# Router logits of a fused attention and expert kernel, taken by linearity from the first norm and the output product

## The edit

The logits are written as a product of the normalised row with the gate. The second norm's row is (h + o W2 - mean) times a scale, h is the first norm's row over its own scale plus its mean, and a gate from which its column mean is taken (`mean_of`) is blind to any mean of a row. So the logits become (near + far) times the second norm's scale: `near` is the turned first-norm row `xT`, which is in the SBUF as float16 parts for the projections, times the centred gate in float16 parts, times the row's standard deviation; `far` is the product of `oT` with W2 times the centred gate, eight more columns of the output product. Phase 11 on TensorE and ScalarE's copy go; phase 12 computes `near` of the next image. The output product of the middle chunk of rows is made in two pieces over two banks, and all chunks take 128 rows. W2 is turned and multiplied by the gate once, in image 0.

```diff
-GAP = {..., 10: 3, 11: 3, 12: 3}
-WARM = {..., 10: 9, 11: 4, 12: 3}
+GAP = {..., 10: 3, 11: 1, 12: 2}
+WARM = {..., 10: 9, 12: 3}
+MIX = ((0, 2, 0, 0, D + NE), (1, 2, D + NE, 0, P), (1, 3, D + NE, P, D + NE), (2, 3, 0, 0, D + NE))
...
-        w2g = sb("w2g", [P, DH, D])
+        w2g = sb("w2g", [P, DH, D + NE])
+        gate16 = sb("gate16", [P, DH, 2, NE], F16)
...
-        x2T = sb("x2T", [P, DH, 3 * P])
-        xT = x2T[...].bitcast(F16)[...]
+        xT = sb("xT", [P, 2, DH, S], F16)
...
+                def turn_output_weights():          # once, image 0, phase 1
+                    pe.wait_ge(s_v, 4)
+                    ... 4 transposes of w2g into pf
+                def fold_gate():                    # once, image 0, phase 3
+                    pe.wait_ge(c_w2T, 1)
+                    ... 4 products of w2T with gateT into pf
...
                 def mix(i):
                     pe.wait_ge(c_oT, i + 1)
-                    for c, (t0, n) in enumerate(CH):
-                        o, bank = (D * c, 2) if c < 2 else (0, 3)
+                    if i == 0:
+                        pe.wait_ge(c_w2G, 1)
+                    for c, bank, o, d0, d1 in MIX:
+                        t0 = CH[c][0]
                         for hf in range(DH):
-                            last = pe.matmul(pa[0:n, bank, o:o + D], oT[:, hf, t0:t0 + n], w2g[:, hf, :],
+                            last = pe.matmul(pa[:, bank, o:o + d1 - d0], oT[:, hf, t0:t0 + P], w2g[:, hf, d0:d1],
                                              start=hf == 0, stop=hf == DH - 1)
...
-                def route(i):
-                    pe.wait_ge(c_x2T, i + 1)
-                    for c in range(3):
-                        for hf in range(DH):
-                            last = pe.matmul(pa[:, 3, NE * c:NE * (c + 1)], x2T[:, hf, P * c:P * (c + 1)],
-                                             gateT[:, hf, :], start=hf == 0, stop=hf == DH - 1)
-                    last.then_inc(M_RTR, 1)
+                def route_near(i):
+                    pe.wait_ge(c_xT, i + 1)
+                    if i == 0:
+                        pe.wait_ge(c_gate, 4)
+                    else:
+                        pe.wait_ge(c_far, i)
+                    for c, (t0, _) in enumerate(CH):
+                        o = 2 * NE * c
+                        for k, (xp, m) in enumerate(((0, 2 * NE), (1, NE))):
+                            for hf in range(DH):
+                                last = pe.matmul(pa[:, 3, o:o + m], xT[:, xp, hf, t0:t0 + P],
+                                                 gate16[:, hf, :, :].rearrange("p k e -> p (k e)")[:, 0:m],
+                                                 start=k == 0 and hf == 0, stop=k == 1 and hf == DH - 1,
+                                                 skip_group_check=True)
+                    last.then_inc(M_NEAR, 1)
...
                     elif p == 5:
                         pe.wait_ge(c_state, 2 * i + 1)
-                        if i:
-                            pe.wait_ge(c_lg, i)
+                        pe.wait_ge(c_near, i + 1)
...
-                    elif p == 11:
-                        pe.wait_ge(c_xs, i + 1)
-                        turn(xs, pa, 2, True).then_inc(M_X2T, 1)
-                    elif p == 12:
-                        route(i)
+                    elif p == 12 and i + 1 < B:
+                        route_near(i + 1)
...
-                        act.wait_ge(M_X2T, i + 1)
-                        act.copy(x2T[:, :, :], pa[:, 2:4, 0:3 * P]).then_inc(c_x2T, 1)
...
-                    elif p == 12:
-                        dve.wait_ge(M_RTR, i + 1)
-                        dve.tensor_copy(lg[:, :, :, GROUP[i][1]], pa[:, 3, 0:3 * NE].rearrange("p (c e) -> p c e", c=3))\
-                            .then_inc(c_lg, 1)
+                    elif p == 12 and i + 1 < B:
+                        take_near(i + 1)
+                def take_near(i):
+                    dve.scalar_tensor_tensor(std[:, :], va[:, :], ung, rs[:, :], ALU.mult, ALU.mult).then_inc(c_std, 1)
+                    dve.wait_ge(M_NEAR, i + 1)
+                    dve.tensor_reduce(near[:, :, :], pa[:, 3, 0:6 * NE].rearrange("p (c k e) -> p c e k", c=3, k=2),
+                                      AX.X, ALU.add).then_inc(c_std, 1)
+                    dve.wait_ge(c_std, 2 * i + 2)
+                    dve.tensor_tensor(near[:, :, :], near[:, :, :], std[:, :].unsqueeze(2).broadcast_to([P, 3, NE]),
+                                      ALU.mult).then_inc(c_near, 1)
...
                 def post(i):
-                    dve.tensor_tensor(h2[0:HP, i % 2, 0:2, :],
-                                      pa[0:HP, 2, :].rearrange("p (c d) -> p c d", c=2),
-                                      h[0:HP, i % 2, 0:2, :], ALU.add)
+                    dve.tensor_tensor(h2[0:HP, i % 2, 0, :], pa[0:HP, 2, 0:D], h[0:HP, i % 2, 0, :], ALU.add)
+                    dve.tensor_tensor(h2[0:HP, i % 2, 1, :].rearrange("p (b d) -> p b d", b=2),
+                                      pa[0:HP, 2:4, D + NE:D + NE + P],
+                                      h[0:HP, i % 2, 1, :].rearrange("p (b d) -> p b d", b=2), ALU.add)
...
+                    dve.wait_ge(c_near, i + 1)
+                    dve.tensor_tensor(far[:, 1, :], pa[:, 3, D + NE + P:2 * D + 2 * NE - P], near[:, 1, :], ALU.add)
+                    dve.tensor_tensor(far[:, 0:3:2, :], pa[:, 2:4, D:D + NE], near[:, 0:3:2, :], ALU.add)\
+                        .then_inc(c_far, 1)
...
                 def second_norm(i):
...
+                    dve.wait_ge(c_far, i + 1)
+                    dve.tensor_tensor(lg[:, :, :, GROUP[i][1]], far[:, :, :],
+                                      rs2[:, :].unsqueeze(2).broadcast_to([P, 3, NE]), ALU.mult).then_inc(c_lg, 1)
```

More of the change, by code:

```diff
@@ L93 @@
 C_IDX = 3 * P
-GAP = {1: 1, 2: 5, 3: 3, 4: 4, 5: 3, 6: 5, 7: 4, 8: 3, 9: 5, 10: 3, 11: 3, 12: 3}
-WARM = {1: 3, 2: 10, 3: 4, 4: 7, 6: 7, 7: 5, 8: 3, 10: 9, 11: 4, 12: 3}
+GAP = {1: 1, 2: 5, 3: 3, 4: 4, 5: 3, 6: 5, 7: 4, 8: 3, 9: 5, 10: 3, 11: 1, 12: 2}
+WARM = {1: 3, 2: 10, 3: 4, 4: 7, 6: 7, 7: 5, 8: 3, 10: 9, 12: 3}
 GAP_ROUTE = 6
@@ L375, in build @@
         wv = sb("wv", [P, DH, P])
-        w2g = sb("w2g", [P, DH, D])
-        undo = sb("undo", [P, 3])
+        w2g = sb("w2g", [P, DH, D + NE])
+        undo = sb("undo", [P, 4])
         small = sb("small", [NSMALL, P])
@@ L380, in build @@
         gateT = sb("gateT", [P, DH, NE])
-        unq, unw, unth = (undo[:, k:k + 1] for k in range(3))
+        gate16 = sb("gate16", [P, DH, 2, NE], F16)
+        mean_of = sb("mean_of", [P, P])
+        unq, unw, ung, unth = (undo[:, k:k + 1] for k in range(4))
         wsc = sb("wsc", [P, NE, 3])
@@ L419, in build @@
         xs = sb("xs", [P, 3, D])
+        std = sb("std", [P, 3])
+        near = sb("near", [P, 3, NE])
+        far = sb("far", [P, 3, NE])
         lg = sb("lg", [P, 3, NE, G])
@@ L471, in build @@
             .rearrange("p (k h n) -> p k h n", k=NR, h=DH)
-        wT = sc[:, 0, 0:2 * DH, :]
-        aam, aamr, apw, apinv, ascale = (sb("attn_" + n, [P, 2]) for n in ("am", "amr", "pw", "pinv", "scale"))
+        wT, w2T = sc[:, 0, 0:2 * DH, :], sc[:, 1, 0:2 * DH, :]
+        aam, aamr, apw, apinv, ascale = (sb("attn_" + n, [P, 3]) for n in ("am", "amr", "pw", "pinv", "scale"))
         am = sb("am", [P, 2, 4])
@@ L507, in build @@
         n_weights = 16 * (3 + 3 * HPH)
-        names = ("embed", "xT", "q", "gated", "state", "scoresA", "scoresB", "ret", "rows", "rowsT", "w2", "x2T",
-                 "router")
+        names = ("embed", "xT", "q", "gated", "state", "scoresA", "scoresB", "ret", "rows", "rowsT", "w2", "near")
         mm = [sem("mm_" + n) for n in names]
-        (M_EMB, M_XT, M_Q, M_G, M_ST, M_SA, M_SB, M_RET, M_ROW, M_RT, M_W2, M_X2T, M_RTR) = mm
+        (M_EMB, M_XT, M_Q, M_G, M_ST, M_SA, M_SB, M_RET, M_ROW, M_RT, M_W2, M_NEAR) = mm
         m_wT, c_wT, m_fold = sem("mm_wT"), sem("c_wT"), sem("mm_fold")
+        c_gate, m_w2T, c_w2T, m_w2G, c_w2G = (sem(n) for n in ("c_gate", "mm_w2T", "c_w2T", "mm_w2gate", "c_w2gate"))
         c_h, c_st, c_mv, c_rs, c_xh = (sem("c_" + n) for n in ("h", "st", "mv", "rs", "xh"))
@@ L517, in build @@
             sem("c_" + n) for n in ("scA", "scB", "sq", "ss", "rg", "rn", "oT", "h2"))
-        c_st2, c_mv2, c_rs2, c_xs, c_hi, c_lo, c_x2T, c_lg = (
-            sem("c_" + n) for n in ("st2", "mv2", "rs2", "xs", "hi", "lo", "x2T", "lg"))
+        c_st2, c_mv2, c_rs2, c_xs, c_hi, c_lo, c_std, c_near, c_far, c_lg = (
+            sem("c_" + n) for n in ("st2", "mv2", "rs2", "xs", "hi", "lo", "std", "near", "far", "lg"))
         c_soft, c_exp, c_prob, m_pT, c_val, c_top, c_pick, m_iT, c_idx = (
@@ L660, in embed, with turn @@
                     last.then_inc(M_EMB, 1)
-                def turn(src, dst, bank, pad):
+                def turn(src, dst, bank):
                     for hf in range(DH):
-                        for c in range(3):
```

(74 more changed lines are left out.)

6 lines of the change are left out of this document (2 added, 4 removed).

## The computation

```python
h = concatenate([patches(x) @ W_embed + b_embed + pos_embed, txt], axis=1)   # 32 images x (196 + 128) rows x 256
xn = layernorm(h)                                     # first norm
q, k, v = per-head products of xn with Wq, Wk, Wv     # 8 heads of 32
ret = groupnorm((q @ k.T * decay) @ v) * gn_w + gn_b
g = xn @ W1
h = h + (g * sigmoid(g) + ret) @ W2                   # the "output product"
x2 = layernorm(h)                                     # second norm
probs = softmax(x2 @ gate_w.T)                        # router: 8 experts
# each expert takes its 81 most probable rows of each image, and
# h[rows] += prob * (gelu(x2[rows] @ w1[e]) @ w2[e])   (256 -> 1024 -> 256)
```

## Baseline

| | |
|---|---|
| median of three runs | 1936.94 us |
| the profiled execution's own time | 1940.43 us |
| its span | 1938.6 us |
| mean granted TensorE clock, share of full | 0.966 |
| PE busy | 1709.4 us, 88% |
| VectorE busy | 1330.1 us, 69% |
| ScalarE busy | 803.9 us, 41% |
| GpSimd busy | 764.7 us, 39% |
| DMA | 304.65 MB, mean 157 GB/s |

### Profiler output for the unedited kernel

One profiled execution on the slowest core, in us unless ns is written; L12 is line 12 of the kernel. 1 busy time (PEld: TensorE's weight loads), 2 busy tenths in 40 slices (PEclk: granted clock), 3 DMA queues, 4 the chain that ended last, 5 costly groups with the idle time before them and its releaser, 6 DMA issues. The chain is left out here.

```text
span 1938.6 us, 38484 instructions
## 1 busy us (share of the span) xinstructions
PE 1709.4 (88%) x15238; PEld 1319.7 (68%) x15238; DVE 1330.1 (69%) x3307; ACT 803.9 (41%) x1518; POOL 764.7 (39%) x598
## 2 busy tenths in 40 slices
PE   4877777679999999999999999999999999899886
PEld 2554666567776777777767777777776777566675
DVE  3677888977687667876687667867787557754432
ACT  0221434333443344444444444344443445355554
POOL 0101313134441654236433644256423543465454
PEclk9998988879999999999999999999999999899998
DMA  9966687759775887778775887688877875456575
GB/s 130 200 145 105 113 194 171 158 107 197 157 162 132 185 174 151 159 159 162 170 154 117 167 173 163 142 157 182 173 141 151 153 166 154 105 164 170 158 234 134
DMA packets 215470, 304.65 MB, mean 157 GB/s; under 512 B 60642, under 2 KB 189882, under 8 KB 196858
## 3 DMA queue, kind: packets, MB, share of 16 engines
q1 hardware_dynamic: 139186, 123.86, 38.3%
q10 hardware_dynamic: 20552, 135.65, 20.6%
q0 software_dynamic: 55552, 42.68, 14.0%
HBM read 242.52 MB, written 59.41 MB: 156 GB/s over the span
## 5 line engine op out<-in xcount | busy, mean ns | idle before, releaser
L865 PE MATMUL pf<-xin,wr 128*128 128x324 f16 (+1 forms) x3456 | 496.2, 289 | 48.1 <-ACT h1f L1006 43.4
L1501 POOL DMA_INDIRECT out_dram<-y,slout x200 | 349.0, 1745 | 477.5 <-ACT y L1034 343.6
L887 PE MATMUL pf<-h,wr 128*128 128x324 f16 (+1 forms) x3456 | 463.7, 289 | 0.0
L1006 ACT ACTIVATE h1f<-pf,wsc 128x324 f32<-128x324 f32 (+1 forms) x576 | 280.1, 498 | 416.9 <-PE pf L865 383.7
L865 PEld LDWEIGHTS pf<-xin,wr 128*128 128x128 f16 x3456 | 315.3, 99 | 176.1 <-ACT h1f L1006 47.9
L1346 DVE SCALAR_TENSOR_TENSOR h<-h1f,wsc,h 128x648 f16<-128x648 f32 (+1 forms) x288 | 259.4, 904 | 199.9 <-ACT h L1014 195.8
L887 PEld LDWEIGHTS pf<-h,wr 128*128 128x128 f16 x3456 | 314.9, 99 | 108.9 <-issue 3.3
L1486 POOL DMA_INDIRECT xg<-x_split,idx x256 | 280.1, 1094 | 249.9 <-DVE idx L1318 146.9
L658 PE MATMUL pa<-we,xt 128*98 128x256 f32 x768 | 175.9, 386 | 0.0
L1014 ACT ACTIVATE h<-h1f,wsc 128x648 f16<-128x648 f32 (+1 forms) x216 | 167.4, 775 | 7.0
L658 PEld LDWEIGHTS pa<-we,xt 128*98 128x98 f32 x768 | 166.1, 245 | 2.4
(11 more groups left out here) (148 smaller groups left out, 2325.6 us busy)
## 6 DMA issues: line engine op xcount, KB each, us to landing
wr<-w_split ACTq DMA_DIRECT2D x128, 1024.0 KB, 6.9
xt<-in_x_dram SPq DMA_DIRECT2D x160, 196.0 KB, 6.5
xt<-in_x_dram SPq DMA_DIRECT2D x96, 189.0 KB, 11.6
w_split<-wr SPq DMA_DIRECT2D x16, 1024.0 KB, 5.3
raw<-in_L_ffn_w_dram SPq DMA_DIRECT2D x24, 512.0 KB, 7.8
xe<-in_x_dram SPq DMA_DIRECT2D x32, 196.0 KB, 9.1
out_dram<-h SPq DMA_DIRECT2D x32, 196.0 KB
x_split<-xhl SPq DMA_DIRECT2D x32, 196.0 KB
```

What stands on the lines that cost most here:

```text
L865: last = pe.matmul(pf[:, m % 2, 0:n], wr[:, e % 2, 0, wp, o:o + P], xin[:, e % 2, hf, xp, 0:n], start=k == 0, stop=k == 5)
L887: last = pe.matmul(pf[:, 2 + dh, 0:n], wr[:, e % 2, 1, wp, o:o + P], hidden(e)[:, hp, f, :], start=k == 0, stop=k == 3 * FO - 1)
L1006: act.activation(h1f[:, m // 2 % 2, m % 2, 0:n], pf[:, m % 2, 0:n], ACT.Gelu, scale=wsc[:, e % NE, 0:1])\
L1501: pool.indirect_dma_start(out=out_rows, out_offset=bass.IndirectOffsetOnAxis(ap=slout[0:n, g % 2, e % NE, c:c + 1], axis=0), in_=y[0:n, e ...
```

## Forecast, written ahead of the run

The prediction took TensorE, busy 88% of the span, to bound the kernel. Removing 93 us, adding 33 us of products and 16 us of idle time and setup gave 44 us saved, 1893 us; it predicted 1892 us, range 1872 to 1914 us.

## On the chip

The kernel now needs 1.1% less time.

The changed kernel takes 1916.5 us (median of 5 runs, 1915.83 to 1926.15) beside 1938.5 us for the kernel before. The ratio is 0.9893, with a 95% interval of 0.9869 to 0.9916: 22 us faster, half of the 44 us forecast, and 2.5 us above the range. The profiled execution took 1916.5 us, its span is 1913.4 us.

The account below looks back on a forecast made before the run.

Parts of the forecast that it names:

- the 44 us forecast: Whole kernel: 93 us removed, less 33 us of added products and 16 us of new idle time and setup.
- 77 us of products: TensorE: busy time removed, 27.3 us for the second norm's turns and 49.7 us for the float32 gate products.
- 28 us for the new float16 near products: TensorE: 384 added float16 products, 12 an image, each with its own weights; bounds 21 to 50 us, 28 us taken.
- 5 us for the wider output product: TensorE's output product: eight columns more and the middle chunk in two pieces, about 5 us more.
- 54 ns taken as the lowest bound: TensorE's new near products: cost per pass by the float16 transposes, 54.8/1024; the float32 gate passes gave 129 ns.
- what leaves TensorE in the steady state comes off the time nearly in full: Whole kernel: TensorE bounds it, busy 88% of the span, and expert products fill its gaps.
- 12 us of new idle time: TensorE waiting for VectorE's about six small operations an image, 184 ns each, about 35 us in all; 12 us charged.
- 16 us of waits removed: TensorE's idle time before the removed work: 5.9 us before the second norm's turns, 10.0 us before the gate products.
- of the same kind: TensorE's scores: their 4.0 us wait for the logits would be replaced by one of the same kind.
- its slower case: Products at 129 ns (50 us), VectorE's 35 us all idle, filler and setup 15 us more: 1949 us; chance of slower 0.03.
- The setup in image 0: Image 0: making W2 times the gate, where there is no filler, costs 4 us more.
- ScalarE's lost copy: ScalarE: one copy an image fewer may shave a little off TensorE's 43.4 us wait for its activations.

## Afterwards

### Why the prediction was half right

**TensorE's work: right in direction, too careful in size.** The forecast took 77 us of products away and 33 us in: 28 us for the new float16 near products and 5 us for the wider output product. They measured 14.4 and 2.2 us. A near pass costs 14.4/384 = 37.5 ns, below the 54 ns taken as the lowest bound from float16 transposes. With 3.0 us of one-time products in image 0, the lines that the change touches sum to -77.0 + 14.4 + 2.2 + 3.0 = -57.4 us; TensorE's busy time as a whole fell by 51.6 us.

**TensorE's idle time: the step that failed.** The forecast said that what leaves TensorE in the steady state comes off the time nearly in full, and gave 12 us of new idle time to VectorE's small operations. Its idle terms cancelled (16 us of waits removed, 12 and 4 us added); measured, idle time grew by 26.4 us, from 229.2 to 255.6 us. The forecast said that the new operations are in line with those TensorE waits for, but it priced them by their number, at 0.18 us each, and did not look at what stands ahead of them in VectorE's order or what else could stop them there. It took the new wait of the scores to be "of the same kind" as the old one of 4.0 us; it became 41.6 us. This wait has two causes, in different images.

**The main cause.** TensorE was busy 51.6 us less, and that made the kernel faster; about 21 us more, nearly the whole of the 22 us that are missing, were lost because one small VectorE operation on which the scores wait was held by GpSimd. The product of near with the standard deviation, 24 elements a partition, reads only SBUF and normally takes 0.18 us. In images 11, 15, 19, 23 and 27 it took 3.1 us, ending with GpSimd's 2.3 us subtraction, and TensorE stood idle for 2.5 to 2.8 us behind it. With that product alone moved behind the output product, where no score waits for it, the kernel took 1895.5 us instead of 1916.5. With GpSimd's subtraction cut to an eighth of its width and VectorE's order as it was, the product took 0.36 us at most and the kernel 1886.5 us. Before the change the scores waited for a copy of the logits out of PSUM instead, which took 0.20 us at most; in image 11 it was done before the subtraction, which then held an expert operation that the scores do not wait for.

**Each hole cost more than its length.** After the 2.5 us wait the granted clock fell: its mean was 0.65 over the next 4 us, and 0.97 over image 11, where it was 1.00 with the product moved. The same products took 49.5 us busy instead of 47.9, and the image 55.4 us instead of 51.5. Over images 9 to 27 the moved product took 10.1 us off TensorE's idle time and 6.8 us off its busy time.

**The early images: the larger part of the new idle time.** The forecast used one average for the whole run. Shared evenly, 60 us saved (44 of products, 16 of waits) less 12 us lost is 1.5 us an image: 12 us off images 1 to 8 and 28 us off images 9 to 27. Measured were 2.8 us more and 26.5 us less. So the middle came out close to its even share, but by luck: the hold cost 16.9 us there, and without it the middle would have gained 43.4 us. Images 1 to 8 have 18.1 of the 26.4 us of new idle time and 25.1 of the 41.6 us that the scores wait for near, and 24.8 us of this wait stayed with the product moved: it is not the hold. In these images VectorE also prepares expert weights (it was busy 79% of the stretch before, TensorE 77%). In image 4 VectorE took 5.0 us before and 5.1 us after from its normalised rows to its read of the router's sums; the removed turns and gate products had been made in that time, and now TensorE waits through it. TensorE's time is worth little there: 14.7 us of dummy products put back lengthened these images by only 2.5 us, while in images 9 to 27, where TensorE was busy 95%, 32.4 us of dummy products cost 14.0 us. Another 5.0 us of the early images went when the subtraction was narrowed; there it had held the operation that makes the standard deviation (1.6 to 1.9 us instead of 0.2 in images 1, 2, 7 and 8). That VectorE's order sets the pace of the early images is read from the trace and agrees with the dummy products; no run shows what they would take with VectorE relieved of the weights, and leaving out four of its six new operations brought them to 396.0 us, no further than the narrow subtraction with all six in place (396.7 us).

**The moved filler.** The forecast's sum gave it no price; only its slower case named one. With the filler and dummy tables of before put back, the kernel took 1909.0 us, 7.5 us less, and the product of near was held in no image, yet images 9 to 27 took 982.3 us, 4.3 us more than in the changed kernel. The new tables therefore caused the five collisions and gained more than these cost; the old ones were better by 3.9 us in images 1 to 8 and by 7.4 us at the end.

**The smaller terms.** The setup in image 0 was forecast at 4 us; image 1 starts 3.1 us later, but a kernel that is the same up to there starts it 2.0 us earlier than the changed one, so no run shows this term by itself. The forecast thought that ScalarE's lost copy might shorten the wait of the expert products for it (43.4 us); that wait grew to 61.2 us. It stayed at 60.8 us with the subtraction narrowed, so the hold is not what makes it; its cause stays open.

### What to carry to other kernels

- When a small vector operation is put on the path of the busiest engine, ask where its operands lie, what stands ahead of it in its engine's order, and what GpSimd does at that moment. Here the reads out of PSUM went through beside GpSimd's subtraction, and an operation with two SBUF inputs took the subtraction's length. Release the waiting engine from the PSUM read and do the SBUF arithmetic later.
- Ask what the removed work stood beside. Work that only filled the time another engine needs anyway turns into a wait when it goes.
- Price saved work by stage. Here a microsecond of TensorE's time was worth a sixth of one in the stretch where it had been busy 77% and VectorE 79%, and 0.43 where it had been busy 95%.
- A hole of 2.5 us in the matmul engine cost 3.9 us in one image, with the granted clock falling after it.

### What the runs showed of the hardware

- A VectorE operation of 24 elements a partition with two SBUF inputs took up to 3.1 us beside GpSimd's subtraction of 768 elements, and at most 0.36 us where that subtraction had 96 elements. The Trainium skill, "SBUF — State Buffer", section "SBUF: two separate sides", says that a VectorE operation with two SBUF inputs and a GpSimd operation that reads SBUF exclude each other from one pair of ports for a whole instruction. The trace agrees on the exclusion. In the five images from 11 to 27 the hold is recorded from 0.7 us ahead of the subtraction's own start (600.79 against 601.50 us), which the page's rule, by which the one that starts first goes first, does not account for; GpSimd's times in a profile are rough. In images 1, 2 and 7 the two starts lie within 0.1 us (92.57 and 92.54 us in image 1).
- VectorE operations that read PSUM ran inside the wide subtraction at their usual length. Before the change the logits copy took its 0.20 us at 398.23 us, with the subtraction from 397.31 to 398.95 us. In the changed kernel the masking of the scores (PSUM and one SBUF input, 1024 elements) took its 1.23 us at 919.73 us, with the subtraction from 918.72 to 921.08 us. A sum over one SBUF input (1024 elements) also took its usual 1.21 us, at 299.50 us, with the subtraction from 299.44 to 301.08 us.
- A float16 pass with its own 128 x 128 weights and 8 or 16 columns cost 37.5 ns of TensorE (14.4 us for 384) in this kernel, and a float32 pass of the same shape with 8 columns 129 ns (49.7 us for 384).
- The granted clock after a hole: in image 11 TensorE was busy 1.50 of 4 us at a mean clock of 1.00, and then had a mean of 0.65 over the next 4 us, while it was busy all the time, 0.93 over the 4 us behind them, and 1.00 again. With the wait gone it kept 1.00 over the whole image.
